# A two-layer attention and feed-forward kernel on eight cores, with 22 of its 31 filler matmul calls taken out

**Trace summary.** One profiled execution on the slowest core, in us unless ns is written; L12 is line 12 of the kernel. 1 busy time (PEld: TensorE's weight loads), 2 busy tenths in 40 slices (PEclk: granted clock), 3 DMA queues, 4 the chain that ended last, 5 costly groups with the idle time before them and its releaser, 6 DMA issues.

```text
span 219.5 us, 4550 instructions; the slowest of 8 cores (214.1 to 219.5 us)
## 1 busy us (share of the span) xinstructions
PE 176.1 (80%) x1817; PEld 142.0 (65%) x1817; DVE 148.2 (68%) x290; ACT 137.8 (63%) x256; POOL 120.1 (55%) x108
## 2 busy tenths in 40 slices
PE   6496987299778887939998669797598989889695
PEld 6253654277445677939977324686498888788594
DVE  2439777059997969649977398439863867783364
ACT  2487999148445889977271457448267797944152
POOL 2032799127638729649999700399204939575200
PEclk9979999769999999996999988999759999999999
DMA  3889984799800092000000000299700000000000
GB/s 45 274 167 305 224 281 112 217 330 250 305 3 0 1 382 99 0 0 3 0 4 0 1 3 0 90 313 306 280 3 0 3 0 3 0 1 4 0 3 13
DMA packets 6446, 22.09 MB, mean 101 GB/s; under 512 B 1317, under 2 KB 3353, under 8 KB 5401
## 3 DMA queue, kind: packets, MB, share of 16 engines
q1 hardware_dynamic: 6425, 21.81, 32.4%
HBM read 21.75 MB, written 0.06 MB: 99 GB/s over the span
## 4 chain that ended last, share of the span: by engine, by line
PE 30%; DVE 24%; ACT 23%; issue 11%; DMA 5%; SPq 3%; POOL 2%; POOLq 0%; DVEq 0%; ACTq 0%
PE banks L625 6%; PE banks L596 6%; DMA key_region<-wkt 5%; ACT S L1014 5%; PE banks L527 4%; DVE macc L1376 4%; PE banks L552 4%; ACT S L1055 3%; DVE S L1393 3%; DVE S L1357 3%; PE banks L678 2%; DVE ssq L1328 2%; POOL ff_region L417 2%; ACT vo_region L1023 2%; ACT S L1003 2%
## 5 line engine op out<-in xcount | busy, mean ns | idle before, releaser
L625 PE MATMUL banks<-ctxN,S 125*112 125x129 f32 x384 | 54.7, 287 | 5.7 <-ACT S L1014 5.7
L625 PEld LDWEIGHTS banks<-ctxN,S 125*112 125x112 f32 x384 | 47.6, 184 | 9.7 <-ACT S L1014 8.7
L596 PE MATMUL banks<-qk,ctxT 128*125 128x224 f16 x288 | 38.2, 276 | 12.3 <-DVE S L1357 6.5
L552 PE MATMUL banks<-key_region,ctxT 128*125 128x512 f16 x144 | 38.2, 408 | 5.4 <-DVE ctxT L1581 3.2
L596 PEld LDWEIGHTS banks<-qk,ctxT 128*125 128x125 f16 x288 | 32.2, 146 | 15.5 <-DVE S L1357 8.4
L417 POOL TENSOR_TENSOR key_region<-key_region,gu_hi_sb 128x440 f16<-128x440 f32 (+1 forms) x20 | 22.4, 1122 | 21.1 <-ACT gu_hi_sb L984 16.0
L1014 ACT ACTIVATE S<-S 125x672 f32<-125x672 f32 x32 | 24.0, 761 | 12.9 <-DVE S L1393 12.9
L552 PEld LDWEIGHTS banks<-key_region,ctxT 128*125 128x125 f16 x144 | 20.0, 147 | 17.0 <-issue 3.6
L1393 DVE TENSOR_TENSOR S<-S,banks 125x672 f32<-125x672 f32 x26 | 21.9, 847 | 6.3 <-ACT msp L1009 5.1
L417 POOL TENSOR_TENSOR wq_sb<-wq_sb,wq_hi 128x512 f16<-128x512 f32 x14 | 17.1, 1229 | 11.7 <-ACT wq_hi L976 11.2
L1055 ACT ACTIVATE S<-banks,mbias 125x224 f32<-125x224 f32 x48 | 18.2, 451 | 8.3 <-PE banks L596 8.2
(11 more groups left out here) (201 smaller groups left out, 353.4 us busy)
## 6 DMA issues: line engine op xcount, KB each, us to landing
wq_sb<-wq SPq DMA_DIRECT2D x8, 512.0 KB, 14.0
key_region<-gu SPq DMA_DIRECT2D x2, 1760.0 KB, 17.4
vo_region<-wo SPq DMA_DIRECT2D x1, 2048.0 KB, 13.6
key_region<-wo SPq DMA_DIRECT2D x1, 2048.0 KB, 9.7
ff_region<-wd SPq DMA_DIRECT2D x1, 1664.0 KB, 8.4
key_region<-wk SPq DMA_DIRECT2D x4, 256.0 KB, 13.4
key_region<-wkt SPq DMA_DIRECT2D x2, 512.0 KB, 13.3
ff_region<-fct SPq DMA_DIRECT2D x1, 1024.0 KB, 18.5
```

Source lines behind the costliest of these rows:

```text
L552: mm = pe.matmul(b[0:KP, :], ctxT16[:, lc, t * KP:(t + 1) * KP], wk16[:, lw, g * HG * HD:(g + 1) * HG * HD], start=(n == 0), stop=(n == 2))
L596: mm = pe.matmul(b[0:KP, j * QG:(j + 1) * QG], ctxT16[:, lc, t * KP:(t + 1) * KP], qk16[:, lq, c], start=(n == 0), stop=(n == 2))
L625: mm = pe.matmul(averages[:, j, :], S[:, u % 2, t, j * 2 * T:(j + 1) * 2 * T], ctxN[:, t, :], start=(t == 0), stop=(t == KT - 1))
```

**Old kernel.**

| what | value |
|---|---|
| time, median of 3 runs | 223.85 us (221.01 to 223.96) |
| profiled execution, its own time | 221.28 us |
| its span (core 1, the slowest) | 219.5 us |
| spans of the eight cores | 214.1 to 219.5 us |
| mean granted TensorE clock of the cores | 0.945 to 0.976 of full speed |
| PE busy | 176.1 us (80%), 1817 matmul records |
| of these, `warm_up` (L532) | 11.4 us, 62 records, mean 327 ns each |
| `ones` as loaded weights (L532, PEld) | 9.9 us, 62 records, mean 233 ns each |

**Task.**

```python
def reference(x, ctx, mask, ...):   # x (8, 56, 256), ctx (8, 1500, 128)
    x = x + L0_xattn(layernorm(x), ctx)   # 16 heads of 128, RMS norm of q and k, softmax over 1500
    x = x + L0_ffn(layernorm(x))          # ternary weights, 256 -> 1024 -> gelu -> 256
    x = x + L1_xattn(layernorm(x), ctx, mask)   # 16 heads, 8 key/value heads, softmax over 1500
    x = x + L1_ffn(layernorm(x))          # top-2 of 8 experts of width 176, and a shared one
    return x
```

**Change tried.** Of the `warm_up` calls, the two in the preamble (7 and 2 matmuls, into the first bank of `PV_BANKS`) stay. All behind the preamble are taken out: three single ones in the first `drain` and two in the second, 4 ahead of the transposes of the hidden activations, 5 and 2 around the layer norm ahead of layer 1, and 4 and 2 around the layer norm ahead of the experts. That is 22 of 31 matmuls, or 44 of 62 records. Nothing else is moved, and every wait stays where it is.

```diff
--- before.py
+++ after.py
@@ -798,12 +798,9 @@
                 attend(u, 1, 2)
                 last_project(u, 0)
                 attend(u, 1, 3)
-                warm_up(1, 1)
                 average_T_half(u, 1)
                 if u < NG:
-                    warm_up(1, 1)
                     head_out_half(u, 1)
-                warm_up(1, 1)
                 last_project(u, 1)
 
             def query_norms(i):
@@ -865,7 +862,6 @@
             for i in range(4, KV1):
                 value_out(i)
             pe.wait_ge(h_act, 2)
-            warm_up(4, 1)
             for n in range(2):
                 pe.wait_ge(h_ready, n + 1)
                 if n == 0:
@@ -883,7 +879,6 @@
                                        start=(l == 0 and o == 0), stop=(l == 1 and o == FO - 1))
             mm.then_inc(f_ps, 1)
             stream_back(f_done, 1)
-            warm_up(5, 1)
 
 
             def fold_part(i):
@@ -892,7 +887,6 @@
                 fold(1, i, bank(FOLD_BANKS1[i]))
 
             stream_T(1, 2)
-            warm_up(2, 2)
             for i in range(2):
                 queries(1, i, bank(QUERY_BANKS1[i]))
             fold_part(0)
@@ -904,9 +898,7 @@
 
 
             stream_back(xadd, projections(2 * NG - 1))
-            warm_up(4, 1)
             stream_T(2, 3)
-            warm_up(2, 1)
             pe.wait_ge(ld_wkT1, 32)
             pe.wait_ge(xnT_ready, 1)
             for k in range(KK):
```

**Effect.** The kernel now needs 2.0% more time.

| | before | after |
|---|---|---|
| time, median of 4 runs | 222.59 us (221.01 to 223.96) | 225.16 us (224.11 to 226.86) |
| ratio to the kernel before | | 1.0205 (95% interval 1.0137 to 1.0272) |
| profiled execution, its own time | 221.28 us | 226.86 us |
| its span | 219.5 us | 225.1 us |
| mean granted clock of the cores | 0.945 to 0.976 | 0.807 to 0.921 |

The kernel became slower, by 2.57 us in the medians (1.2%) and by 2.05% in the ratio. The interval reaches to both sides of 2%. The profiled execution after is the slowest of its four.

What follows compares the result with a forecast made beforehand. Took the kernel as bound by short serial VectorE, GpSimd and ScalarE steps, with TensorE right behind; 223.85 - 0.3 + 3.2 (experts) + 2.3 (queries and scores) gives about 229.0 us, range 224.0 to 233.0.

Steps and rivals of the forecast that it cites:

- What the removal frees: Fillers in the chain before the hidden transposes and the queries: next inputs are ready hardly earlier, so 0.3 us off.
- Experts: their 3.18 us of matmuls at half the clock: Behind the layer norm at 205.2 to 208.2: the expert matmuls take 6.4 us at the lower level, 3.2 us more.
- Queries and scores of layer 1 at half the clock: Ahead of layer 1: some 2 to 3 us of queries and scores run at half speed, 2.3 us more.
- strongest way to a time that is not slower: Clock holds in the layer-norm gaps, or its low stretch at 158 only comes earlier at no more cost: 223.5 us.
- The first drain and the ternary layer: May lose a little without fillers; left out of the sum because a low stretch is there already.

**Why the prediction was right, and where its sum was not.**

**The cause.** The kernel became slower because TensorE's granted clock falls to 0.50, its lower level of 1.2 GHz, in gaps that the fillers had bridged, and the work behind the gap starts at that level. The largest and cleanest part lies ahead of the experts. Without fillers of full width there, the clock was 0.50 over the start of the expert matmuls on all 32 cores of four kernels (three without any, one with fillers of 2 columns), in stretches of 6.8 or 10.2 us. With them there was a stretch at 0.50 behind the layer norm on 8 of 32 cores, of 3.4 us each. From the layer norm to the end took 16.0 to 16.6 us on average in the first four kernels and 14.4 to 15.0 in the others. With the eight fillers at that place alone put back it fell from 16.0 to 14.6 us. That it is the clock, and not something else that a filler does, was shown with fillers of 2 columns in the same places: 225.57 to 227.06 us in undisturbed executions (no die slowed), against 220.53 in the only one of the kernel before on that chip (medians of all: 226.79 against 224.31), 16.5 us from the layer norm to the end, and a clock that fell from 1.00 to 0.50 while the profile called TensorE busy for 1.40 of 2 us.

The Trainium skill ("TensorE: Matmul & The Clock Gate", Part 1: The HAM clock gate) says that the array is throttled by default and that recent activity releases it to 2.4 GHz. The trace agrees: 0.50 from 204 to 208 us without the fillers, 1.00 with them, on the same core number.

**What the removal frees, put at 0.3 us.** Right that it is small; no stage shows that anything was freed. The chain of waits of the kernel before had 0.89 us of fillers ahead of the transposes of the hidden activations and 0.64 us ahead of the queries. With the seven of the first drain and the hidden activations put back, the ternary layer took 15.3 us; it took 15.3 to 15.9 in the four kernels that had them and 16.0 to 16.7 in the four that did not. They paid by 0.1 to 1.4 us. As the prediction had argued, a filler in the chain stood where another engine's result was about to land.

**Experts: their 3.18 us of matmuls at half the clock, 3.2 us more.** Right in its mechanism, twice too large. From the layer norm to the end took 15.8 us on cores that were never granted 0.81, against 14.2 on seven of the eight cores before, which is 1.6 us. The step that failed is that all of the 3.18 us would run at the lower level. The chain of waits shows 4.49 us on core 6, and 4.48 to 4.54 on all cores without 0.81: the clock came back to 1.00 while these matmuls ran, after some 3 us of them.

**Queries and scores of layer 1 at half the clock, 2.3 us more.** This step failed in its reason. The queries did slow down: the last of their matmuls started 7.3 to 8.1 us behind the layer norm, against 6.4 before. But the first maximum of layer 1 started 16.4 to 16.8 us behind it, against 16.4 before, so that 0 to 0.4 us of it went on into the layer. What layer 1 lost, it lost in another stretch at 0.50, near 155 us, as TensorE comes out of a wait in the middle of the first units. On cores without 0.81 layer 1 took 65.6 us after and 64.1 before. That stretch was there on all 8 cores after, and on 3 of 8 before, but on 6 of 8 in a second sample of the same kernel, which took 65.2 us. Putting the layer's own seven fillers back did not remove it (8 of 8 cores), and taking only them out gave 65.0 us. With every filler in place a stretch of 6.8 us there cost 2.0 us on five of six cores (65.5 to 65.7 us for the layer, against 63.6 on the cores without it). With the same stretch, on its five cores with one of 6.8 us and without 0.81, the kernel after took 65.8 to 66.0 us, only 0.3 more. The rest of the loss is how often the stretch comes: on 9 of 16 cores in the two samples of the kernel before, on 15 of 16 in the kernel after and the one with fillers of 2 columns. The cores of one execution are no independent samples, so that this count is not proof. So 0.4 to 1.5 us were lost in layer 1, and how much of that the fillers cause stays open. With only the layer's seven fillers out, the ratio even said 1.0117 (1.0019 to 1.0216), which is 0.4 to 4.7 us, and the stages do not show where. The prediction had read a stretch at 0.50 near 158 us in the kernel before, and had named as its strongest way to a time that is not slower that this stretch only comes earlier and costs no more there. In part that is what layer 1 showed: the stretch is the kernel's own. But it did not move; a second one came ahead of it, over the queries, and that one cost 0 to 0.4 us and not 2.3.

**The first drain and the ternary layer, left out because they had a low stretch already.** The ternary layer lost 0.7 us (16.6 us against 15.9), 0.5 of it in the 32 matmuls of the second ternary product (1.66 us against 1.19). The low stretch that it had already did not protect it: another followed 7 to 14 us after the end of the first, and on seven of eight cores it began 2.3 to 4.1 us ahead of the layer norm of layer 1 and covered most of these matmuls. What the first drain itself lost was not measured.

**The sum.** 0.7 + 0.4 to 1.5 + 1.6 makes 2.7 to 3.8 us by the traces. The medians say 2.6 us, and the ratio, 1.0205 (1.0137 to 1.0272), would be 4.6 us. The forecast of 229.0 us said 5.2 us over the 223.85 of before, or 2.3%. 225.16 lies in its range of 224.0 to 233.0, and the way that it named, the clock, was the right one; its two large terms were each too big, and the term that it left out was not nothing. That 2.3% came so close to the 2.05% of the ratio is in part luck: the stages account for 2.7 to 3.8 us only, and where the rest of the ratio's 4.6 us lies stays open.

Single times could not carry more than this. With only the expert fillers back the median was 223.86 us and with only those of the drain and the hidden activations 223.36, both below the 224.31 of the kernel before; in undisturbed executions they took 221.88 and 222.58 us, and 220.96 to 224.24, against a single one of 220.53. With only those of layer 1 back the kernel took 225.23 to 228.20, no less than with none back (224.11 to 226.86, in other launches); in its profiled execution six cores had the level of 0.81. The slowest of eight cores sets each, the cores of one execution reach the ternary layer up to 9 us apart, and a level of 0.81 comes and goes: with it, layer 1 took up to 68.4 us. The medians of the unchanged kernel differed from each other by 1.14 us.

**What to carry to other kernels.**

Matmuls of ones in TensorE's waits are no waste by their busy time: look at what follows the wait. Where dense matmuls on the critical path follow at once (the experts here), fillers of full width were worth 1.6 us, about half of the 3 us that those matmuls ran before the clock was back; where something slower is waited for next (the queries here), the queries' own loss hardly reached the next stage. Judge such a change by stages and core by core, since the time of the slowest of eight cores hides 1 us easily, and never by one sample of the kernel before.

**What the runs showed of the hardware.**

- Fillers of 2 columns with full 128x128 weight loads did not hold the clock: it fell to 0.50 at 207.5 us, with TensorE busy for 1.40 and 1.39 of 2 us by the profile in the stretches from 204 and 206 (core 6). With 128 columns, around the same layer norm, it stayed at 1.00 while TensorE was busy for 0.96 of 2 us (204 to 206, core 6 of the kernel before). So the profile's busy share alone did not tell whether the clock would hold.
- There was a third granted level, 0.81, in some executions of several of these kernels, on 2 to 8 of the 8 cores for up to 54 us of layer 1. The Trainium skill ("TensorE: Matmul & The Clock Gate", Part 1, the warning on the peak-current limiter) names a limiter that takes a whole die to 13/16 of the clock once three of its cores run dense matmuls. The level agrees. That it takes the whole die did not show: in the kernel after, cores 0 and 1 had it and cores 2 and 3 stayed at 1.00 outside their stretches at 0.50. In each of the five kept traces that show it, both cores of a pair (0 and 1, 2 and 3, 4 and 5, 6 and 7) had it in layer 1, or neither.
